# Picking each node's last edge in slot order, out of chunks of 32 marked edges

## The edit

The numbers of the nodes' chunks are written into a further column of the inputs and travel with them to the slots. `edge_places` holds three numbers for every edge (its `dst`, its rank and its row) and is gathered once per tile of slots, 32 edges (384 bytes) per slot. VectorE picks out of them the last edge of the slot's node. The gathers of `dst` chunks, of single edges' places, the scatters to `place_table`, this table and the two shifting matmuls are gone. The node types are loaded as rows, on ScalarE's queue, and transposed by TensorE; `dst` is loaded earlier, and some clears are moved. The sample count takes the last chunk whose first `dst` is not above the node (`is_ge`). The diff, cut to its core:

```diff
-        x_slots = dram("x_slots", [SLOTS_N, HID + 1])
-        place_table = dram("place_table", [SLOTS_N, 2], I32)
-        edge_places = dram("edge_places", [TILES * P, 2])
+        x_slots = dram("x_slots", [SLOTS_N, HID + 2])
+        edge_places = dram("edge_places", [TILES * P, 3])
...
         big_arena.used = 0
-        x_nodes = big_arena.take([ST, HID + 1])
+        x_nodes = big_arena.take([ST, HID + 2])
         big_arena.used = 0
-        x_nodes_int = big_arena.take([ST, HID + 1], I32)
-        type_i = big_arena.take([ST], I32)
+        x_nodes_int = big_arena.take([ST, HID + 2], I32)
+        type_i = big_arena.take([P], I32, ST)
+        type_rows = big_arena.take([P], F32, ST)
         type_f = big_arena.take([ST])
         hot_types = big_arena.take([TYPES, ST])
...
+        marks = big_arena.take([EC, 3], F32, EP)
+        assert big_arena.used <= at_rest
+
+        big_arena.used = at_rest
         part = big_arena.take([EC], F32, EP)
-        assert big_arena.used <= at_rest
-
-        big_arena.used = at_rest
-        pairs = big_arena.take([EC, 2], F32, EP)
-        chunk_dst = big_arena.take([ST, CHUNK], I32)
-        starts_later = big_arena.take([ST, CHUNK])
+        chunk_marks = big_arena.take([TILES_N, CHUNK, 3])
+        picked = big_arena.take([TILES_N, CHUNK])
+        taken = big_arena.take([TILES_N, CHUNK])
+        found = big_arena.take([TILES_N])
+        place_f = big_arena.take([TILES_N, 2])
...
-            sp.wait_ge(s_clear, 1)
-            with nc.allow_non_contiguous_dma("types of the nodes"):
-                sp.dma_start(type_i[:, 0:FULL], ntype[0:FULL * P].rearrange("(t p) -> p t", p=P)).then_inc(s_types_in, 16)
-                sp.dma_start(type_i[0:NODES - FULL * P, FULL:ST], ntype[FULL * P:NODES].rearrange("(p o) -> p o", o=1)).then_inc(s_types_in, 16)
             sp.wait_ge(s_pads, 1)
-            sp.dma_start(x_slots.rearrange("(t p) c -> p t c", p=P), pad_fill.unsqueeze(1).broadcast_to([P, TILES_N, HID + 1])).then_inc(s_x_init, 16)
+            sp.dma_start(x_slots.rearrange("(t p) c -> p t c", p=P), pad_fill.unsqueeze(1).broadcast_to([P, TILES_N, HID + 2])).then_inc(s_x_init, 16)
             sp.wait_ge(s_edges_clear, 1)
             sp.dma_start(dst_i[1:EP - 1, :], bass.AP(dst.tensor, EC - 1, [[EC, EP - 2], [1, EC + 2]])).then_inc(s_dst_in, 16)
             sp.dma_start(dst_i[0:1, 1:EC + 2], dst[0:EC + 1].rearrange("(o e) -> o e", o=1)).then_inc(s_dst_in, 16)
             sp.dma_start(dst_i[EP - 1:EP, 0:LEFT + 1], dst[EDGES - LEFT - 1:EDGES].rearrange("(o e) -> o e", o=1)).then_inc(s_dst_in, 16)
+            sp.wait_ge(s_edges_clear, 2)
             for t, a in ((src_i, src), (ety_i, etype)):
                 sp.dma_start(t[0:EP - 1, :], a[0:EDGES - LEFT].rearrange("(p e) -> p e", e=EC)).then_inc(s_edges_in, 16)
                 sp.dma_start(t[EP - 1:EP, 0:LEFT], a[EDGES - LEFT:EDGES].rearrange("(o e) -> o e", o=1)).then_inc(s_edges_in, 16)
             for k, s in enumerate((*s_row_out, *s_first_out)):
                 sp.dma_start(primer[:, k, :], x[0:1, 0:16]).then_inc(s, DMA_START)
 
+            sp.wait_ge(s_marks, 3)
+            sp.dma_start(edge_places.rearrange("(p e) c -> p e c", e=EC), marks).then_inc(s_marks_out, 16)
             sp.wait_ge(s_x_out, 16 * ST)
             slot_rows = x_slots.rearrange("(t p) c -> p t c", p=P)
             sp.dma_start(emb_all[:, 0:BT, :], slot_rows[:, 0:BT, :]).then_inc(s_emb_in[0], 16)
...
-            sp.wait_ge(s_pairs, 2)
-            sp.dma_start(edge_places.rearrange("(p e) c -> p e c", e=EC), pairs).then_inc(s_pairs_out, 16)
-            sp.wait_ge(s_zeros, 2)
-            sp.dma_start(place_table.rearrange("(t p) c -> p t c", p=P), no_place.unsqueeze(1).broadcast_to([P, TILES_N, 2])).then_inc(s_pad_out, 16)
+            sp.wait_ge(s_zeros, 1)
...
             output_weights(0)
-            sp.wait_ge(s_place_out, 16 * ST)
-            sp.dma_start(places[:, :, :], place_table.rearrange("(t p) c -> p t c", p=P)).then_inc(s_places, 16)
...
             pool.wait_ge(s_slot, 1)
             pool.wait_ge(s_pads, 2)
             pool.wait_ge(s_x_in, 32)
             pool.wait_ge(s_x_init, 16)
+            pool.wait_ge(s_chunk, 1)
             for t in range(ST):
                 n = min(P, NODES - t * P)
                 pool.indirect_dma_start(out=x_slots, out_offset=bass.IndirectOffsetOnAxis(ap=slot_of[0:n, t:t + 1], axis=0),
                                         in_=x_nodes[0:n, t, :], in_offset=None).then_inc(s_x_out, 16)
-            pool.wait_ge(s_chunk, 1)
-            for t in range(ST):
-                pool.indirect_dma_start(out=chunk_dst[:, t, :], out_offset=None, in_=dst.rearrange("(c e) -> c e", e=CHUNK),
-                                        in_offset=bass.IndirectOffsetOnAxis(ap=chunk_i[:, t:t + 1], axis=0)).then_inc(s_chunk_in, 16)
...
 
-            def place_gathered(t):
-                pool.indirect_dma_start(out=place_in[:, t, :], out_offset=None, in_=edge_places,
-                                        in_offset=bass.IndirectOffsetOnAxis(ap=end_i[:, t:t + 1], axis=0)).then_inc(s_place_in, 16)
-
-            def place_stored(t):
-                n = min(P, NODES - t * P)
-                pool.indirect_dma_start(out=place_table, out_offset=bass.IndirectOffsetOnAxis(ap=slot_of[0:n, t:t + 1], axis=0),
-                                        in_=place_i[0:n, t, :], in_offset=None).then_inc(s_place_out, 16)
+            def marks_gathered(t):
+                pool.indirect_dma_start(out=chunk_marks[:, t, :, :].rearrange("p e c -> p (e c)"), out_offset=None,
+                                        in_=edge_places.rearrange("(k e) c -> k (e c)", e=CHUNK),
+                                        in_offset=bass.IndirectOffsetOnAxis(ap=emb_all[:, t, HID + 1:HID + 2].bitcast(I32), axis=0)).then_inc(s_place_in, 16)
 
             def first_nodes_stored():
-                pool.wait_ge(s_slot_node, 1)
+                for b in range(2):
+                    pool.wait_ge(s_emb_in[b], 16)
+                pool.wait_ge(s_marks_out, 16)
                 lines_at = iter(range(TILES_N))
 
                 def more_lines(n):
                     for _ in range(n):
                         line_stored(0, next(lines_at))
 
-                more_lines(4)
-                pool.wait_ge(s_end, 1)
-                pool.wait_ge(s_pairs_out, 16)
-                for t in range(ST):
-                    place_gathered(t)
-                    more_lines(t % 3 == 2)
+                for t in range(TILES_N):
+                    if t == 12:
+                        pool.wait_ge(s_slot_node, 1)
+                    marks_gathered(t)
+                    more_lines(t >= 12 and t % 3 == 2)
                 more_lines(2)
                 pool.wait_ge(s_place, 1)
-                pool.wait_ge(s_pad_out, 16 * (PADS + 1))
-                for t in range(ST):
-                    place_stored(t)
-                    more_lines(t % 3 == 2)
-                more_lines(3)
-                pool.wait_ge(s_places, 16)
+                pool.wait_ge(s_pad_out, 16 * PADS)
                 for t in range(TILES_N):
                     query_stored(0, t)
-                    more_lines(t % 4 == 3 and t < 28)
+                    more_lines(t % 4 != 3)
...
+            pe.wait_ge(s_types_f, 1)
+            pe.transpose(bank(3, P, 0, ST), type_rows, ident[0:ST, 0:ST]).then_inc(s_types_t, 1)
...
-            def next_starts():
-                pe.wait_ge(s_start, 1)
-                pe.wait_ge(s_etc, 2)
-                pe.matmul(bank(0, P, 0, ST), next_one[:, :], start_of[:, 0:ST], start=True, stop=False)
-                pe.matmul(bank(0, P, 0, ST), wrap_one[:, :], start_of[:, 1:ST + 1], start=False, stop=True).then_inc(s_next, 1)
-
...
+            act.wait_ge(s_clear, 1)
+            act.dma_start(type_i[0:FULL, :], ntype[0:FULL * P].rearrange("(t p) -> t p", p=P)).then_inc(s_types_in, 16)
+            act.dma_start(type_i[FULL:ST, 0:NODES - FULL * P], ntype[FULL * P:NODES].rearrange("(o p) -> o p", o=1)).then_inc(s_types_in, 16)
             act.dma_start(x_nodes[:, 0:FULL, 0:HID], x[0:FULL * P, :].rearrange("(t p) d -> p t d", p=P)).then_inc(s_x_in, 16)
...
+                if n == 0:
+                    act.wait_ge(s_marks_out, 16)
                 act.activation(q_all[:, b * BT:(b + 1) * BT, :].rearrange("p t d -> p (t d)"), ps[:, 3, 0:BN], copy).then_inc(s_qc, 1)
...
-            dve.memset(type_i, -1.0).then_inc(s_clear, 1)
+            dve.memset(type_i, -1).then_inc(s_clear, 1)
             chained(dve.memset(pad_fill, 0.0))
             dve.memset(pad_fill_int[:, HID:HID + 1], NODES).then_inc(s_pads, 1)
-            own.step(dve.memset(dst_i, -1))
+            dve.memset(dst_i, -1).then_inc(s_edges_clear, 1)
             own.step(dve.memset(src_i, 0))
             chained(dve.memset(ety_i, 0))
             dve.memset(zeros[:, :], 0.0).then_inc(s_edges_clear, 1)
-            dve.memset(rel_mats[:, :, :, :], 0.0).then_inc(s_rel, 1)
```

(135 more changed lines are left out.)

## The program it belongs to

```python
def gt_layer(x, src, dst, ntype, etype, Wk, Wq, Wv, Wa, pri, Watt, Wmsg, skip, g, b):
    n = x.shape[0]
    k = typed_linear(x, ntype, Wk).reshape(n, H, HS)
    q = typed_linear(x, ntype, Wq).reshape(n, H, HS)
    v = typed_linear(x, ntype, Wv).reshape(n, H, HS)
    k_j, q_i, v_j = (k[src], q[dst], v[src])
    kw = rel_apply(k_j, etype, Watt)
    a = (kw * q_i).sum(-1) * pri[:, etype].T / SQRT_D
    amax = jax.ops.segment_max(a, dst, num_segments=n)
    ex = jnp.exp(a - amax[dst])
    den = jax.ops.segment_sum(ex, dst, num_segments=n)
    alpha = ex / (den[dst] + 1e-16)
    m = rel_apply(v_j, etype, Wmsg)
    agg = jax.ops.segment_sum(alpha[..., None] * m, dst, num_segments=n)
    out = jax.nn.silu(typed_linear(agg.reshape(n, HID), ntype, Wa))
    al = jax.nn.sigmoid(skip[ntype])[:, None]
    out = out * al + x * (1.0 - al)
    mu = out.mean(-1, keepdims=True)
    var = ((out - mu) ** 2).mean(-1, keepdims=True)
    return (out - mu) / jnp.sqrt(var + EPS) * g + b

emb = x
for l in range(2):
    emb = gt_layer(emb, src, dst, ntype, etype, Wk[l], ..., ln_b[l])
return layernorm(x + emb @ Wff + bff)
```

## Baseline

| | |
|---|---|
| time, median of 3 runs | 2718.8 us (2717.51 to 2721.25) |
| profiled execution | 2726.9 us, its span 2725.1 us |
| busy share of the span | PE 63%, DVE 60%, ACT 35%, POOL 68% |
| indirect gathers of lines (L753, POOL) | 1505.3 us in 1568 instructions |
| mean granted TensorE clock | 0.715 of full speed |

### Profiler output for the unedited kernel

How to read it: one execution, slowest core, us unless ns; L and a number is a source line. 1 busy time by engine, 2 the same in 40 slices (tenths; PEclk the granted TensorE clock), 3 DMA queues, 4 the chain that set the end, 5 groups by cost and what they waited for, 6 DMA issues and landing times.

```text
span 2725.1 us, 44605 instructions
## 1 busy us (share of the span) xinstructions
PE 1718.2 (63%) x9046; PEld 1404.3 (52%) x9046; DVE 1645.0 (60%) x3881; ACT 966.1 (35%) x1628; POOL 1843.0 (68%) x1910
## 2 busy tenths in 40 slices
PE   1663367666766676666477376767667666667564
PEld 0331356555655565656344265656556556556353
DVE  5322376766666666767456377666666666766464
ACT  0331243333334333433255243433333343333231
POOL 5666777777777777776434777777777777777342
PEclk9986677766776776677689677666677776767655
DMA  5854788887878787887244688888888887887310
GB/s 120 222 161 129 222 249 248 249 235 230 251 231 243 225 256 230 243 237 214 62 164 195 198 252 256 236 238 252 238 234 251 246 236 235 255 236 226 99 24 12
DMA packets 635408, 568.37 MB, mean 209 GB/s; under 512 B 105589, under 2 KB 561981, under 8 KB 628806
## 3 DMA queue, kind: packets, MB, share of 16 engines
q0 software_dynamic: 92896, 268.20, 33.2%
q1 hardware_dynamic: 258008, 152.27, 19.9%
q10 hardware_dynamic: 284250, 145.56, 18.5%
HBM read 391.49 MB, written 190.83 MB: 214 GB/s over the span
## 4 chain that ended last, share of the span: by engine, by line
PE 39%; ACTq 18%; issue 16%; ACT 9%; SPq 5%; POOL 5%; DVE 4%; DMA 4%; POOLq 0%; DVEq 0%
PE ps L1035 19%; ACTq L1240 8%; PE ps L989 7%; ACTq L1241 7%; ACT small L1229 4%; ACT small L1271 3%; ACTq L1276 3%; PE ps L890 2%; PE ps L1020 2%; SPq L607 2%; SPq L608 2%; PE ps L1021 2%; PE ps L1010 2%; PE ps L870 1%; POOL x_slots L685 1%
## 5 line engine op out<-in xcount | busy, mean ns | idle before, releaser
L753 POOL DMA_INDIRECT big<-line_table,slot_idx x1568 | 1505.3, 960 | 505.0 <-issue 464.4
L1035 PE MATMUL ps<-big 128*128 128x136 f32 x3136 | 656.5, 391 | 6.8 <-DVE big L1705 3.3
L1035 PEld LDWEIGHTS ps<-big 128*128 128x128 f32 x3136 | 623.9, 293 | 51.3 <-issue 50.0
L989 PE MATMUL ps<-big,small 128*128 128x128 f32 x3136 | 538.7, 325 | 99.7 <-DMA big<-q_table 67.9
L989 PEld LDWEIGHTS ps<-big,small 128*128 128x128 f32 x3136 | 464.8, 228 | 116.3 <-issue 79.6
L1229 ACT ACTIVATE small<-small,part_minus 128x1024 f32<-128x1024 bf16 x196 | 223.5, 1140 | 701.6 <-issue 657.4
L1705 DVE TENSOR_TENSOR big<-big,ps 128x512 f32<-128x512 f32 x392 | 243.1, 682 | 284.4 <-ACT small L1253 279.2
L1271 ACT ACTIVATE small<-ps 128x408 f32<-128x408 f32 x588 | 266.0, 471 | 373.3 <-PE ps L1035 370.1
L1010 PE MATMUL ps<-ident,small 128*128 128x128 f32 x98 | 46.2, 472 | 523.7 <-ACT small L1246 494.0
L1659 DVE TENSOR_TENSOR big<-big,ps 128x512 f32<-128x512 f32 x392 | 265.0, 676 | 77.7 <-PE ps L989 63.6
L1010 PEld LDWEIGHTS ps<-ident,small 128*128 128x128 f32 x98 | 17.7, 181 | 542.4 <-ACT small L1246 511.5
(11 more groups left out here) (238 smaller groups left out, 1770.5 us busy)
## 6 DMA issues: line engine op xcount, KB each, us to landing
row_table<-small ACTq DMA_DIRECT2D x196, 408.0 KB
big<-q_table SPq DMA_DIRECT2D x1078, 64.0 KB
small<-rel_rows SPq DMA_DIRECT2D x98, 512.0 KB
big<-q_table ACTq DMA_DIRECT2D x490, 64.0 KB
row_table<-small ACTq DMA_DIRECT2D x98, 272.0 KB
big<-line_table,slot_idx POOLq DMA_INDIRECT x1568
small<-reset_rows SPq DMA_DIRECT2D x196, 64.0 KB
small<-row_table SPq DMA_DIRECT2D x196, 8.5 KB
```

Of the source, the lines that this page charges most:

```text
L753: pool.indirect_dma_start(out=lines[:, e.b, t, :], out_offset=None, in_=line_table, in_offset=bass.IndirectOffsetOnAxis(ap=slot_idx[e.b][: ...
L989: mm = pe.matmul(bank(j % 2, P, t % QT * P, (t % QT + 1) * P), spread[:, t, :], window[e.u][:, t, :], start=True, stop=True)
L1035: mm = pe.matmul(bank(2 + (UNITS * e.r + unit) % BANKS, P, at, at + SUMS), hot[e.u][:, t, :], lines[:, e.b, t, AT_SUMS:LINE], start=True, ...
```

## On the chip

The kernel now needs 1.2% less time.

| | before | after |
|---|---|---|
| time, median of 4 runs | 2720.03 us (2717.51 to 2721.44) | 2688.66 us (2683.08 to 2691.21) |
| ratio, with 95% interval | | 0.9883 (0.9865 to 0.9901) |
| profiled execution, its span | 2726.9 us, 2725.1 us | 2689.3 us, 2687.5 us |
| first line gather of the edge stage | 279.77 us | 246.43 us |

The medians differ by 31.4 us; the interval of the ratio is 27 to 37 us. The first line gather moved forward by 33.3 us; from it to the end of the span there were 2445.3 us before and 2441.1 us after. So most of the difference arises ahead of that gather.

A forecast was written before the change was run, and what follows sets the result against it. It took GpSimd's issues to bound the stage until the picking ends at 150 us, then TensorE to 236 us; 6.7 us landing and 3 us indices put the first gather at 246 us, 34 us earlier: 2685 us, between 2671 and 2704.

The forecast's parts named there:

- The time moves with the first line gather: Edge groups and all behind them keep their work, so the time moves with the first line gather, before at 279.77 us.
- Not all of the 55 us of issue shortens the path: GpSimd before the edge groups: 43 fewer indirect DMAs save 55 us of issue, partly hidden while TensorE prepared the first tiles.
- The start stays about where it is: Start of the node stage: scatters now wait for chunk numbers, earlier dst load offsets this; 85 us, against inputs at 82.42 us.
- Marks issued by 134 us, landed 5 us later, picked by 150 us: GpSimd, then VectorE: 38 issues take 49 us from 85 us; marks land; nine operations at 1.23 us end the picking.
- TensorE is the slower one: 3.65 us a tile to 236 us: Behind the picking: GpSimd's 56 issues would end at 222 us, TensorE's 23 more tiles after tile 8 at 236 us.
- 6.7 us to land and 3 us for the indices: first gather at 246 us: End of the node stage: landing and indices follow TensorE's end at 236 us; first gather comes 34 us earlier.
- The strongest way to no gain: lines keep the old rhythm of 5.1 us: Line stores: four buffers each wait for their store; last line at 269 us, gather at 279 us, time 2718 us.

## Looking back

### Why the prediction was right

The main cause of the gain is the work that went from GpSimd's queue ahead of the query stores: 43 fewer indirect DMAs and no round trip through a table in DRAM. The marks are the three numbers of each edge, and the picking is VectorE's search among them for each slot's last edge. The first query store came 70.0 us earlier (225.26 us before, 155.25 us after). Of these, 33.3 us arrived at the first line gather of the edge stage (279.77 to 246.43 us), and 31.4 us in the time (2720.03 to 2688.66 us). The other 36.7 us went back behind the picking: at the first query store 24 line stores were still to be made instead of 7, 17 more issues or some 22 us, and there were some 15 us of new waits for TensorE, which needs 14.9 us for a batch of four tiles. So part of the 70 us is only another order of the stores. GpSimd before the change, its first input scatter and its first query store:

```profile
30.11 1.19 POOL L685 DMA_INDIRECT x_slots<-big,slot_of  x1 [25.41 <-DMA x_slots<-big]
...
225.26 0.99 POOL L703 DMA_INDIRECT q_table<-big,places  x1 [8.23 <-DMA places<-place_table]
```

That an issue ahead of the picking counts in full was shown by putting eight more there, 10.3 us: the kernel took 2695.94 us, against 2684.77 us with the same eight behind the picking. How the gain divides between the issues and the round trip was not tried by itself, nor was the other order of the stores in the kernel before.

The steps of the prediction, one by one:

- **The time moves with the first line gather.** It did: 33.3 us there, 31.4 us (27 to 37) in the time. It does not hold for a few microseconds: with the earlier loads alone in the old kernel the first gather stood at 271.45 and 275.23 us, against 279.77 and 279.04 us in the old kernel, and the time stayed the same (ratios 1.0001 and 0.9998, each known to 0.0013).
- **Not all of the 55 us of issue shortens the path.** Right. GpSimd's stretch from the first input scatter to the first line gather shrank from 249.7 to 213.0 us, by 36.7 us. It begins 3.3 us later.
- **The start stays about where it is.** Right: inputs at 83.41 us against an estimate of 85 us. The input scatters wait for the chunk numbers and began at 33.44 instead of 30.11 us; the earlier load of `dst` had these numbers ready at 32.36 instead of 40.75 us. Putting the old element-wise type load back at the head of SyncE's queue moved the first mark gather from 84.1 to 88.1 us, and the ratio from 0.9883 to 0.9915, with overlapping intervals. Against the kernel with eight more issues behind the picking, which ran beside it, it took 7.3 us more (2692.03 against 2684.77 us): so the earlier loads, worth nothing by themselves in the old kernel, seem to hold the start in the changed one.
- **Marks issued by 134 us, landed 5 us later, picked by 150 us.** The issue ended at 132.1 us; the picking ended at 154.4 us. The last marks were waited for until 141.5 us, 9.5 us behind their issue, not 5; line stores, 128 rows of 8 KB each, were in flight around them. That the instruction's end is not the landing is also what the Trainium skill says (Perfetto Trace Analysis, section DMA Instruction — SWDGE (GPSIMD)): the profiler's end is the end of the descriptors, not of the data's movement. The trace agrees: the instruction took 0.94 us. And the picking took 12.8 us, not 11: the four operations that read one of the three interleaved numbers took 1.51 us each, the others 1.23 us or less. That this part is on the path was shown by eight more issues among the mark gathers: 10.3 us more to the first query store, ratio 0.9925 instead of 0.9883 (the same eight behind the picking: 0.9888).
- **TensorE is the slower one: 3.65 us a tile to 236 us.** Right, 3.50 us a tile: the copy of tile 8 ended at 155.8 us, that of tile 31, 23 tiles further, at 236.4 us. Eight more issues of GpSimd behind the picking cost 1.1 us of 10.3, and left the ratio at 0.9888. So the two errors, picking 4.4 us late and tiles 0.15 us faster (3.5 us over 23 tiles), all but cancelled, which is luck.
- **6.7 us to land and 3 us for the indices: first gather at 246 us.** The sum was right, 246.43 us, but its last term was not what it said: behind the last copy GpSimd still had stores to issue, the last at 241.54 us, 5.1 us behind that copy; it landed 2.1 us later, and the indices followed. In the last batch the room that GpSimd had before is used up. That these 7.2 us come near the 6.7 us forecast for a landing is luck too.
- **The strongest way to no gain: lines keep the old rhythm of 5.1 us.** They did not: that rhythm was three place stores to one line, and those are gone. From the store of tile 13 (175.69 us) to that of tile 25 (221.62 us) a line came every 3.8 us.

### What to carry to other kernels

When one engine hands out indirect DMAs one by one, count them by where they stand: eight issues more cost 10.3 us ahead of the wait that ends last, and 1.1 us behind it, where another engine set the rhythm. Data that is needed in another order can be looked up in that order: here the key travelled with rows that were scattered anyway, and two scattering and gathering rounds became one wider gather. A few microseconds won at the head of an execution whose later stages vary by as much need not be seen in the time.

### What the runs showed of the hardware

TensorE's granted clock fell while it waited for the picking. The windows of the changed kernel (TensorE, weight loads, VectorE, ScalarE, GpSimd busy, granted clock, DMA share, GB/s):

```profile
84.00:135.00 51.00, 38.37 (x193) 22.55 (x192) 12.26 (x14) 19.69 (x23) 38.71 (x40) 0.98 0.84 217
135.00:155.00 20.00, 0.00 (x0) 0.00 (x0) 12.93 (x13) 1.02 (x1) 0.00 (x0) 0.50 0.36 108
155.00:246.00 91.00, 69.01 (x332) 33.38 (x332) 35.32 (x46) 37.13 (x41) 55.63 (x56) 0.93 0.54 210
```

It was 0.98 of full speed while TensorE worked ahead of the picking and 0.50, the level of 1.2 GHz, while TensorE ran nothing. From 155.8 to 161.2 us, behind the wait, it was still 0.54; the first twelve products there took 5.29 us, the same number at 225 us 3.37 us. So the wait seems to have cost some 2 us more than its length.

On VectorE, 1024 elements a partition took 1.51 us where one operand lay at every third word, and 1.23 us where all lay side by side. The Trainium skill states such a cost (Vector Engine (DVE) Microarchitecture Reference, section 5.2, Measured stream behaviour on trn2): a port has its full rate only for pairs of adjacent words, and single words cost about 0.65 of a cycle each or more. The trace agrees in kind, but not in size: the 0.28 us here are 0.27 ns an element, while 0.65 of a cycle is an estimated 0.68 ns at the 0.96 GHz of that section; for a step of three words the measurement decides.

With the earlier loads alone, a scatter of GpSimd issued beside a two-operand bf16 operation of VectorE of 4.43 us took 5.39 us and ended 1.1 us behind that operation; the next one took 1.27 us, and most scatters of the changed kernel took 0.96 us. The Trainium skill has a lock of this kind (SBUF — State Buffer, section SBUF: two separate sides): VectorE and GpSimd share a pair of ports, a VectorE operation with two inputs in SBUF takes it against a GpSimd operation that reads SBUF, and whichever starts first blocks the other for the whole instruction. The trace agrees as to the scatter, if a scatter counts as such a reader, which no run here shows. It does not show the reverse: in the kernel before the same VectorE operation began at 30.94 us, 0.4 us ahead of the end of a scatter, and took 4.43 us all the same.
